# Attention and MLP of a diffusion transformer block in one program block, with part of the MLP's preparation beside the last 16 attention units

### What is the reference?

```python
B, N, H, NH, HD, MLP = 2, 2048, 576, 16, 36, 2304
mod = swish(c) @ w_mod + b_mod
sh_msa, sc_msa, g_msa, sh_mlp, sc_mlp, g_mlp = split(mod, 6, axis=1)
xn = ln(x) * (1 + sc_msa) + sh_msa
q, k, v = heads(xn @ w_qkv + b_qkv)
q, k = ln(q, g_q), ln(k, g_k)
attn = softmax(q @ k.T * HD ** -0.5)
x = x + g_msa * (merge(attn @ v) @ w_proj + b_proj)
xn2 = ln(x) * (1 + sc_mlp) + sh_mlp
x = x + g_mlp * (gelu(xn2 @ w1 + b1) @ w2 + b2)
```

### Which lines change?

Attention and MLP become one program block. All their tiles get fixed addresses, so that MLP tiles lie where attention tiles are dead in the last group. During that group (units u = 0 to 15, steps s = 0 to 7) each engine runs pieces of the MLP's preparation between its attention instructions; ScalarE's and VectorE's loops of that group are unrolled. The low parts of the projection and up-projection weights, made by VectorE before, are made by GpSimd in two operations per row block, except the 64-row tails. What is left follows attention: the four lots of down-projection weights, the second batch's denominators, and chunk 0's projection and layer norm. The functions of steady chunks do the same operations as before.

```diff
+    LOTS = (5, 5, 4, 4)
+    HIGHS = (9,) + (6,) * W1_PIECES
+    SUMS_AT, ADD_IN, MULTIPLY_IN, HIGH_IN, LOW_IN = ({u0 + 2 * k: k for k in range(KC)} for u0 in (4, 5, 6, 7, 7))
+    def sync_early(self, sp, u):
+        if u == 0:
...
+            self.load_piece(sp, 0)
+            self.load_piece(sp, 1)
+            self.load_den(sp, 0)
+        if u == 1:
...
+            self.load_x(sp, 0)
...
+        if u == 2:
+            self.store_rden(sp, 0)
+        if u == 3:
+            sp.wait_ge(self.rden_stored, 16)
+            self.load_sums(sp, 0, (0, 1))
+        if u in self.SUMS_AT and self.SUMS_AT[u] >= 2:
+            self.load_sums(sp, 0, (self.SUMS_AT[u],))
+        if u in (5, 8, 11):
+            self.load_piece(sp, u // 3 + 1)
...
+    def sync(self, sp):
...
+        sp.wait_ge(self.ends.pv_done, self.UNITS_DONE * STEPS + 1)
+        self.load_lot(sp, 0)
+        self.load_lot(sp, 1)
+        self.load_den(sp, 1)
+        self.store_rden(sp, 1)
+        self.load_lot(sp, 2)
+        self.load_lot(sp, 3)
...
+    def low_rows(self, pool, n, ks):
+        _, w, cols, words, _ = self.piece(n)
+        for k in ks:
+            pool.wait_ge(self.high, sum(self.HIGHS[:n]) + k + 1)
+            pool.tensor_scalar(words[:, k, :], words[:, k, :], WS, None, ALU.mult).then_inc(self.scaled, 1)
+        for k in ks:
+            pool.wait_ge(self.scaled, n * KF + k + 1)
+            last = pool.tensor_tensor(w[:, KF + k, cols], words[:, k, :], w[:, k, cols], ALU.subtract)
...
+    def gpsimd_early(self, pool, u):
+        if u == 2:
+            self.low_rows(pool, 0, (0, 1, 2))
+        if u == 3:
+            self.low_rows(pool, 0, (3,))
+        if u >= 5 and (u - 5) % 3 < 2:
+            k = 2 * ((u - 5) % 3)
+            self.low_rows(pool, (u - 5) // 3 + 1, (k, k + 1))
...
+    def scalar_early(self, act, u, s):
+        if 1 <= u < 4 and s in (1, 4, 6):
+            self.high_part(act, 0, 3 * (u - 1) + (1, 4, 6).index(s))
+        if u >= 4 and s in (2, 6):
+            self.high_part(act, (u - 4) // 3 + 1, 2 * ((u - 4) % 3) + (2, 6).index(s))
+        if u in self.HIGH_IN and s == 0:
+            self.high_o(act, 0, self.HIGH_IN[u])
...
+    def vector_early(self, dve, u, s):
...
+        if u == 1 and s == 2:
+            self.invert_den(dve, 0)
+        if u in self.ADD_IN and s == 2:
+            self.add_o(dve, 0, self.ADD_IN[u])
+        if u in self.MULTIPLY_IN and s == 2:
+            self.multiply_o(dve, 0, self.MULTIPLY_IN[u])
+        if u in self.LOW_IN and s == 5:
+            self.low_o(dve, 0, self.LOW_IN[u])
+        if u in (4, 7, 10, 13) and s == 7:
+            self.low_tail(dve, u // 3 - 1)
...
+        self.low_tail(dve, self.PIECES - 1)
+        dve.wait_ge(self.gates_loaded, 16)
+        project(0, 0)
+        self.invert_den(dve, 1)
+        lot_low(0)
+        lot_low(1)
+        self.wait_low(dve, self.PIECES)
+        nc.vector.memset(self.xlo[KT:P, KF, :], 0.0).then_inc(self.xlo_zero, 1)
+        low_x(0, range(KC))
```

More of the change, by code:

```diff
@@ L3 @@
 from concourse import mybir
+from collections import namedtuple
 from contextlib import ExitStack
@@ L357, in split_products, with attention_mlp @@
         yield xlo[:, KF, tokens], w[:, 8, cols]
-def attention(nc, keep, x, sums_dram, den_dram, y_dram, wq):
+def attention_mlp(nc, keep, place, x, sums_dram, den_dram, rden_dram, y_dram, wq, out, w_proj, b_proj, w1, b1, w2, gates_dram):
     with ExitStack() as ctx:
-        sb = lambda n, s, d: ctx.enter_context(nc.sbuf_tensor("at_" + n, s, d))
         sem = lambda n: ctx.enter_context(nc.semaphore("at_" + n))
@@ new lines, in attention_mlp @@
+        vr = sb("vr", [P, 2, NT, RP], F32R, 196992)
+        oT = sb("oT", [VW, CH], F32, 201856)
+        tstk = sb("tstk", [P, QK, P], F16, 203904)
+        txc = sb("txc", [P, QK, HD], F32, 205952)
+        xy = sb("xy", [P, KC * P], F32, 207104)
+        nmv = sb("nmv", [P, NT, 2], F32, 209664)
+        nrstd = sb("nrstd", [P, 2, NT], F32, 209792)
+        tssq = sb("tssq", [P, 2, QK], F32, 209920)
+        diag = sb("diag", [P, P], F16, 209984)
+        nmax = sb("nmax", [P, 1], F32, 210240)
@@ L382, in attention @@
[L382 to L389, removed]
-        pgate = keep.gate[:, 16:20]
[L392 to L404, removed]
@@ L441, in attention @@
         g_scores, g_max, g_diag, g_row, g_done = sem("g_scores"), sem("g_max"), sem("g_diag"), sem("g_row"), sem("g_done")
+        ends = Ends(t_mm, t_stored, scores_ready, head_ready, pv_done, exp_done, oT_ready, oT_stored, n_lo)
+        rest = Mlp(nc, ctx, keep, place, ps, ends, x, sums_dram, den_dram, rden_dram, out, w_proj, b_proj, w1, b1, w2, gates_dram)
         block = ctx.enter_context(nc.Block())
@@ L561, in _ @@
                     head(U // NCH + 1)
+                if G == GROUPS - 1:
+                    rest.gpsimd_early(pool, u)
+            rest.gpsimd(pool)
         @block.scalar
@@ L669, in _ @@
                     unit(0, 0)
-                with act.Fori(0 if G else 1, UNITS - 1) as u:
-                    unit(G, u)
+                if G == GROUPS - 1:
+                    for u in range(UNITS - 1):
+                        unit(G, u)
+                else:
+                    with act.Fori(0 if G else 1, UNITS - 1) as u:
+                        unit(G, u)
                 unit(G, UNITS - 1)
             keep_oT(GROUPS * UNITS)
+            rest.scalar(act)
         @block.vector
@@ L1103, in _ @@
-        @block.gpsimd
-        def _(pool):
-            pool.wait_ge(gates_loaded, 16)
-            for J in range(CHUNKS):
-                pool.wait_ge(mv_ready, J + 1)
-                pool.tensor_tensor(rstd[:, 0, :], mv[:, :, 1], keep.eps[:, 0:TPC], ALU.add).then_inc(var_ready, 1)
-                pool.wait_ge(var_ready, J + 1)
-                pool.tensor_tensor(rstd[:, 1, :], rstd[:, 0, :], keep.power[:, 0:TPC], ALU.pow).then_inc(rstd_ready, 1)
-                pool.wait_ge(y_ready, J + 1)
-                for i in range(TPC):
-                    row = x1[:, bass.ds((J % 2) * TPC + i, 1), :].rearrange("p a n -> p (a n)")
-                    last = pool.tensor_tensor(row, row, gates[:, bass.ds(J // NCH, 1), 2, :].rearrange("p a n -> p (a n)"), ALU.add)
-                last.then_inc(x1b_ready, 1)
@@ new lines, in __init__, with total, den_half, up_bank @@
+        self.sides = sides
+        self.per_chunk = [sum(loads[a::2]) for a in range(2)]
+        self.so_far = [sum(loads[k % 2:k + 1:2]) for k in range(KC)]
+    def total(self, k):
+        return self.slot[:, k % 2, 0, :]
+    def den_half(self, t, b):
+        return t[b * NCH:(b + 1) * NCH, :, :].rearrange("c h t -> (c h t)").rearrange("(p n) -> p n", p=P)
+    def up_bank(self, f):
+        return self.ps[:, f % 2, :]
+    def pair(self, r):
+        return self.ps[:, 2 + 2 * (r % 2):4 + 2 * (r % 2), 0:HALF]
@@ new lines, in landed_of, with credits, load_sums @@
+    def landed_of(self, n):
+        return 16 * sum(5 if q == 0 else 3 for q in range(n % 2, n + 1, 2))
+    def credits(self):
+        for n, (s_, credit) in enumerate(((self.stored, 16), (self.gelu_done, 2), (self.hlo_ready, 2), (self.xlo_ready, 1))):
+            self.nc.vector.memset(self.keep.gate[:, 24 + n:25 + n], 0.0).then_inc(s_, credit)
+    def load_sums(self, sp, J, ks):
+        for k in ks:
+            rows = P if k < KF else KT
+            loaded = self.held_loaded[k % 2]
+            if k >= 2:
+                sp.wait_ge(self.olo_ready, J * KC + k - 1)
+            for side in self.sides(k):
+                for part in range(2):
+                    sp.dma_start(self.slot[side:side + rows, k % 2, part, :],
+                                 self.sums_dram[part, J:J + 1, k * P:k * P + rows, :].rearrange("c d t -> (c d) t")).then_inc(loaded, 16)
+                for p0, p1, h, heads in head_rows(k):
+                    den = self.rden_dram[J:J + 1, h:h + heads, :].rearrange("c h t -> (c h) t")
+                    sp.dma_start(self.slot[side + p0:side + p1, k % 2, 2, :], bcast(den, 1, (p1 - p0) // heads)).then_inc(loaded, 16)
@@ new lines, in load_x, with load_piece @@
+    def load_x(self, sp, J):
+        sp.wait_ge(self.stored, 16 * J if J else 16)
+        sp.dma_start(self.x1[:, (J % 2) * TPC:(J % 2 + 1) * TPC, :],
+                     self.xf[J * CH:(J + 1) * CH, :].rearrange("(i p) n -> p i n", p=P)).then_inc(self.x_loaded, 16)
+    def load_piece(self, sp, n):
+        w, _, cols, words, _ = self.piece(n)
+        landed = self.landed[n % 2]
+        if n >= 2:
+            self.wait_low(sp, n - 1)
+        sp.dma_start(words[:, 0:KF, :], w[0:KF * P, cols].rearrange("(k p) n -> p k n", p=P)).then_inc(landed, 16)
+        for half in range(2):
+            sp.dma_start(words[half * KT:(half + 1) * KT, KF, :], w[KF * P:H, cols]).then_inc(landed, 16)
+        if n == 0:
+            for row in (64, 96):
+                sp.dma_start(self.bias[row:row + 1, :], self.b_proj.unsqueeze(0)).then_inc(landed, 16)
```

(297 more changed lines are left out.)

414 lines of the change are left out of this document (101 added, 313 removed).

### Where does the old version spend its time?

One profiled execution on the slowest core, in us unless ns is written; L12 is line 12 of the kernel. 1 busy time (PEld: TensorE's weight loads), 2 busy tenths in 40 slices (PEclk: granted clock), 3 DMA queues, 4 the chain that ended last, 5 costly groups with the idle time before them and its releaser, 6 DMA issues. The chain is left out here.

```text
span 2974.1 us, 43644 instructions
## 1 busy us (share of the span) xinstructions
PE 2791.4 (94%) x14764; PEld 1441.4 (48%) x14764; DVE 2008.1 (68%) x2665; ACT 1535.3 (52%) x2211; POOL 690.3 (23%) x496
## 2 busy tenths in 40 slices
PE   4579999999999999999999999359999999999999
PEld 1334444444444444444444444126675766757666
DVE  5568888888888888888888899565344353443521
ACT  2457777778877777777777777342112111121110
POOL 0143256632233343333333310010000000000000
PEclk9789999999999999999999999669999999999999
DMA  5142223222211111111111100451202112021100
GB/s 168 64 84 52 53 65 82 72 64 50 50 37 34 31 31 33 29 34 28 34 28 33 30 13 14 146 166 34 80 7 85 54 32 85 9 78 54 33 17 17
DMA packets 201780, 157.00 MB, mean 53 GB/s; under 512 B 146982, under 2 KB 147494, under 8 KB 201522
## 3 DMA queue, kind: packets, MB, share of 16 engines
q1 hardware_dynamic: 199976, 152.17, 18.6%
q10 hardware_dynamic: 1676, 3.02, 0.3%
HBM read 87.49 MB, written 34.09 MB: 41 GB/s over the span
## 5 line engine op out<-in xcount | busy, mean ns | idle before, releaser
L705 DVE TENSOR_TENSOR at_plo<-at_p 128x1024 fp32r<-128x1024 f32 x1024 | 1266.9, 1257 | 215.8 <-ACT at_p L616 206.6
L616 ACT ACTIVATE at_p<-at_ps 128x1024 f32<-128x1024 f32 x1024 | 1048.3, 1026 | 424.9 <-PE at_ps L833 423.8
L845 PE MATMUL at_ps<-at_plo,at_vr 128*37 128x512 f32 x2048 | 1070.7, 590 | 0.0
L842 PE MATMUL at_ps<-at_p,at_v 128*73 128x512 bf16 x2048 | 796.3, 389 | 0.4 <-DVE at_plo L705 0.3
L1288 PE MATMUL ml_ps<-ml_w2s,ml_hid 128*128 128x288 f16 x3456 | 429.8, 287 | 2.0 <-issue 2.0
L1309 PE MATMUL ml_ps<-ml_xhi,ml_w 128*128 128x512 f16 x1296 | 400.9, 382 | 11.9 <-ACT ml_g L1139 9.0
L1288 PEld LDWEIGHTS ml_ps<-ml_w2s,ml_hid 128*128 128x128 f16 x3456 | 338.7, 98 | 87.9 <-issue 2.5
L842 PEld LDWEIGHTS at_ps<-at_p,at_v 128*73 128x73 f16 x2048 | 232.7, 114 | 239.8 <-DVE at_plo L705 1.7
L845 PEld LDWEIGHTS at_ps<-at_plo,at_vr 128*37 128x37 f32 x2048 | 233.6, 114 | 221.3
L525 POOL TENSOR_TENSOR at_tssq<-at_tssq,head_eps 128x8 f32<-128x8 f32 x112 | 124.1, 1108 | 925.2 <-DVE at_tssq L679 925.2
L861 PE MATMUL at_ps<-wq,at_xhi 128*128 128x432 f16 x1008 | 297.1, 350 | 19.1 <-DVE at_txc L683 18.6
(11 more groups left out here) (157 smaller groups left out, 2317.6 us busy)
## 6 DMA issues: line engine op xcount, KB each, us to landing
head_sums<-at_oT SPq DMA_DIRECT2D x256, 72.0 KB
ml_held<-head_sums SPq DMA_DIRECT2D x64, 256.0 KB
at_xy<-in_x SPq DMA_DIRECT2D x32, 288.0 KB, 2.8
ml_x<-in_x SPq DMA_DIRECT2D x8, 1152.0 KB, 5.6
out<-ml_x SPq DMA_DIRECT2D x7, 1152.0 KB, 4.5
wm<-in_L_cond_w_mod SPq DMA_DIRECT2D x6, 1152.0 KB, 14.3
ml_hid<-in_L_cond_w SPq DMA_DIRECT2D x5, 1152.0 KB, 5.6
ml_held<-head_rden SPq DMA_DIRECT2D x24, 216.0 KB
```

The source lines that it names most:

```text
L616: act.activation(p[:, s % NP, :], ps[:, 2 * (s % 2):2 * (s % 2) + 2, :].rearrange("p a n -> p (a n)"), ACT.Exp).then_inc(exp_done, 1)
L705: nc.vector.tensor_tensor(plo[:, s % NP, :], p[:, s % NP, :], high, ALU.subtract).then_inc(plo_ready, 1)
L842: nc.tensor.matmul(acc[0:VW, bass.ds((U % 2) * CH, CH)], v16[:, h % 2, 2 * s + a, 0:VW], high, start=(s == 0 and a == 0), stop=False, skip ...
L845: last = nc.tensor.matmul(acc[0:RW, bass.ds((U % 2) * CH, CH)], vr[:, h % 2, 2 * s + a, 0:RW], plo[:, s % NP, a * CH:(a + 1) * CH], start= ...
```

### What were the times without the change?

| what | us |
|---|---|
| median of 3 runs | 2977.52 |
| profiled execution, its own time | 2975.9 |
| span of that profile | 2974.1 |
| busy in the span: TensorE / VectorE / ScalarE / GpSimd | 2791.4 / 2008.1 / 1535.3 / 690.3 |
| start of attention's last copy on ScalarE | 1880.70 |
| TensorE busy in 1860 to 1880 / 1880 to 1900 / 1900 to 1946 | 20.00 / 0.66 / 9.83 |
| TensorE busy in 1946 to 1970 / 1970 to 2000 / 2000 to 2050 | 12.71 / 10.01 / 50.00 |
| granted TensorE clock, mean of the span | 0.972 |
| granted clock in 1900 to 1946 / 2000 to 2050 / 2050 to 2120 | 0.57 / 0.96 / 1.00 |

### Did it help?

Change in run time: -1.6%.

| | before | after |
|---|---|---|
| median of 4 runs, us | 2978.39 (2975.45 to 2980.61) | 2931.16 (2929.62 to 2934.74) |
| ratio, 95% interval | | 0.9844 (0.9827 to 0.9861) |
| span of the profile, us | 2974.1 | 2929.1 |
| start of the copy ahead of attention's last 16 units, us | 1708.14 | 1710.50 |
| start of attention's last copy, us | 1880.70 | 1910.48 |

The kernel became about 47 us faster. Between attention's end and the end of the first up-projection 73.1 us went. Attention ended 29.8 us later: its last 16 units took 27.4 us longer, and 2.4 us lie ahead of them. Four profiles of kernels that are alike up to there put that point between 1709.22 and 1711.32, so a single profile is uncertain by about 2 us. What is left over, 1.7 us of the 45.0 between the two spans, lies at the very end: the last 432 down-projection matmuls took 54.77 us before and 53.09 after; no run shows why.

A forecast was written before the change was run, and what follows sets the result against it. The prediction took a serial preparation, not TensorE, to bound the kernel between attention and the steady MLP. From 2977.5 us it took 68 saved behind attention and added 30 lost in the last units: 2940 us, range 2922 to 2962.

The forecast's parts named there:

- 68 us saved behind attention: Between attention's last instruction and the end of the first up-projection: about 102 us instead of 170.
- 30 us lost in attention's last 16 units: Attention's last 16 units: nearly full VectorE gets 22 us and 15 us more, with at most 13 us of room, plus bubbles.
- What remains behind attention, forecast 102 us: After attention: projection, layer norm, two lots of down-projection weights, x and the up-projection stay, about 102 us together.
- layer norm: Behind attention: about 10 us from the projection's last product to the normalised rows.
- two lots of down-projection weights: Behind attention: VectorE lowers them ahead of x's remainders, estimated at 7 us, or 10 by a time measured beside GpSimd's additions.
- x itself: Behind attention, ahead of the up-projection: 6 us for x.
- up-projection with clock and stalls: End of the stage behind attention: 54.39 us, with 5 us for clock and stalls.
- upper bound of 17 us: Projection behind attention: 112 matmuls take at most 17 us, nearer 15 with a warm clock.
- The step that failed: Last 16 units: each added two-operand GpSimd operation costs VectorE about 1.1 us; 20 of them cost 22 us.
- VectorE's room in these units: Last 16 units: VectorE is nearly full, subtractions taking 147.0 of 160 us, so at most 13 us are free.
- The way to the other side: Last units: 40 GpSimd operations and late sums stall attention's chain by 76 us, time 2985 us; chance of slower 0.06.

### Why was the prediction right, and which terms were off?

The forecast was 2940 us (2922 to 2962), from 68 us saved behind attention and 30 us lost in attention's last 16 units. Measured were 2931.16 us, from 2978.39. The saving behind attention came about as forecast; that the loss came out near 30 us was luck, as two of its terms were off and made up for each other.

The main cause of the measured gain is that denominators, chunk 0's sums, x and the cutting of two weight matrices no longer stand in series between attention and the first projection. With these pieces moved behind attention again, and the single block, the fixed addresses and the unrolled loops kept, the kernel took 2977.79 us, the time of before, and TensorE waited 71.6 us for chunk 0's sums. With the change, TensorE goes from attention's last product to the projection with no wait.

**What remains behind attention, forecast 102 us.** Measured were 96.9, against 170.0 before. The parts were those named: projection 13.8 (forecast 15), layer norm 9.5 (10), the batch's denominators and two lots of down-projection weights 8.9 (10 for the lots), x itself 7.3 (6), up-projection with clock and stalls 57.4 (59.4). With 15 us for the projection the pieces forecast add up to 100; 102 needs the upper bound of 17 us that was named beside it. This stage gave 73 us instead of 68, the largest part of the 9 us between forecast and measurement; the last 16 units lost 2.6 us less than forecast, and 1.7 us lie in the last down-projection; against these stand 2.4 us by which the last units began later.

**The last 16 units, forecast 30 us longer.** They took 27.4 us longer, but the sum hid two errors. The step that failed is the one that charged VectorE for GpSimd's 20 operations of two operands alone, 22 us. Those of one operand hold it too. A subtraction of 1.21 us takes 2.31 beside two operands and 1.68 beside one, so 20 of each cost about 20 x 1.10 + 20 x 0.47 = 31 us. Added up one by one in the trace, VectorE's operations beside these 40 were lengthened by about 29 us, as some lost less than the full amount. Two runs bear this out. With the two-operand operations replaced by one-operand ones the last 16 units took 11.8 us less, where the estimate is 12.4 and holding by two operands alone would have given 22. With all 40 gone and the low parts made by VectorE (15 us of its own work) they took 16.6 us less, so the 40 had cost about 32.

The other error made up for it: VectorE's room in these units was taken as 13 us at most. In the run with VectorE's own low parts, 15 us of these and 17 us of sums, 64-row remainders and one reciprocal were added, and the units took 10.8 us longer than before (183.4 against 172.6), so about 21 us found room. Some 12 us of it is idle time: in these units VectorE was idle for 16.7 us before and for 4.8 in that run. Much of the rest is closer spacing: in that run eight subtractions in a row, from 1781.73, took 9.26 us (1.15 from start to start), where five, from 1774.93, took 6.43 before (1.30). Whether the unrolled loops had a part in it is not shown; with the loops unrolled and no work moved the units took 173.1 us.

By the Trainium skill (SBUF — State Buffer, section on the two separate sides of SBUF), a VectorE operation with two SBUF inputs and a GpSimd operation that reads SBUF exclude each other, and the later one is blocked for the earlier one's whole length. The trace agrees that one operand is enough (1.68 us against 1.21) and that GpSimd is held as well: one multiplication of 576 columns, usually about 2 us, took 8.41 us beside seven VectorE operations back to back. It agrees on the length for two operands, where GpSimd came first, as at 1865.86:

```profile
1857.47 8.41 POOL L1207 TENSOR_SCALAR ml_words<-ml_words 128x576 f32<-128x576 f32 x1 [6.35 <-ACT ml_w L1257]
1865.86 1.28 POOL L1210 TENSOR_TENSOR ml_w<-ml_words,ml_w 128x576 f16<-128x576 f32 x1
```

A subtraction that began at 1865.90 took 2.32 us, 1.11 more than alone, and 1.24 us of GpSimd's 1.28 were left. Beside the one-operand multiplication at 1804.28 the subtraction lost 0.47 us of a profiled span of 1.74; what fills the rest of that span is not shown, and the measured loss decides.

**The way to the other side.** The strongest way named to a slower kernel (2985 us) was that all 40 operations of GpSimd hold VectorE and that late loads of the sums stall it in order, 76 us in all. Its first half came true and cost 29 to 32 us; the second did not: in the last units VectorE waited for a load once, 0.7 us for the denominators, and never for the sums.

### What carries over to other kernels?

Moving work from between two stages into the stage before gains at most its serial chain, here 72 us, less what it adds to that stage, here 27 us through VectorE; merging the code of two stages without moving the work brought nothing. Before such work goes to GpSimd, count what it does to VectorE: here one VectorE operation of 0.75 us was cheaper for VectorE itself than GpSimd's two operations that replaced it, which held it for up to 0.47 + 1.10 = 1.57 us, and with the work back on VectorE the kernel took 2912.25 us instead of 2931.16. A mean over operations that are partly beside the other engine hides the cost; the longest one in a short stretch shows it.

### What did the runs show of the hardware?

Nearly every GpSimd operation on 128x576 lengthened one VectorE operation, by an amount that went with its operands (0.47 us for one in most cases, about 1.10 for two) and not with its own profiled span. That span ran from 1.28 to 2.28 us for the same subtraction of weights and reached 8.41 us for one multiplication. It can take in GpSimd's wait for VectorE: a span of 2.26 us began at 1807.23, beside a VectorE subtraction that ran until 1808.35, and 1.14 us of it were left after that. VectorE's 64-row remainders were lengthened by somewhat less: 0.76 us alone, 1.12 beside one operand and 1.73 beside two.
